# Two graph and expert layers on one core: second layer's last groups of 8 and 8 tiles, graph rows first, four places for gathered rows

**Trace summary.** How to read it: one execution, slowest core, us unless ns; L and a number is a source line. 1 busy time by engine, 2 the same in 40 slices (tenths; PEclk the granted TensorE clock), 3 DMA queues, 4 the chain that set the end, 5 groups by cost and what they waited for, 6 DMA issues and landing times. The chain is left out here.

```text
span 872.0 us, 10529 instructions
## 1 busy us (share of the span) xinstructions
PE 730.4 (84%) x2824; PEld 442.2 (51%) x2824; DVE 522.6 (60%) x1070; ACT 514.2 (59%) x525; POOL 393.0 (45%) x333
## 2 busy tenths in 40 slices
PE   6999999999977883999869977579989887989760
PEld 2444445544457772885434433245433377878650
DVE  5465545483735511668598998898977466113242
ACT  0075763275944450448799999967699643545330
POOL 2500002167811577465688510010588216776664
PEclk9999999999979995999979989889999998989885
DMA  9999999757983574787748856546971134778672
GB/s 351 402 422 425 426 424 422 318 170 244 344 292 109 152 228 129 212 232 237 266 156 280 300 185 206 188 145 197 308 263 36 37 113 144 234 223 249 187 232 62
DMA packets 87897, 208.07 MB, mean 239 GB/s; under 512 B 13216, under 2 KB 63936, under 8 KB 71584
## 3 DMA queue, kind: packets, MB, share of 16 engines
q1 hardware_dynamic: 61632, 159.36, 52.0%
q0 software_dynamic: 10512, 24.57, 8.5%
q10 hardware_dynamic: 15696, 23.47, 7.9%
HBM read 165.93 MB, written 41.42 MB: 238 GB/s over the span
## 5 line engine op out<-in xcount | busy, mean ns | idle before, releaser
L1254 PE MATMUL bank<-slot,XS 128*128 128x512 f32 x1024 | 460.9, 607 | 22.7 <-ACT slot L1111 12.7
L1254 PEld LDWEIGHTS bank<-slot,XS 128*128 128x128 f32 x1024 | 196.5, 196 | 264.7 <-issue 231.7
L1097 ACT ACTIVATE slot<-slot,tiny 128x2048 f32<-128x2048 f32 x64 | 127.6, 1993 | 118.0 <-DVE slot L612 118.0
L487 POOL DMA_INDIRECT xs_d<-XNR,sli x128 | 166.0, 1297 | 63.6 <-issue 37.4
L504 POOL DMA_INDIRECT AG<-ys_d,sli x128 | 161.2, 1259 | 59.4 <-issue 40.0
L617 DVE SCALAR_TENSOR_TENSOR slot<-slot 128x2048 f32<-128x2048 f32 x64 | 146.4, 2287 | 41.5 <-ACT slot L1099 41.5
L441 POOL TENSOR_TENSOR rs<-ve,nhalf 128x4 f32<-128x4 f32 (+1 forms) x29 | 39.0, 1345 | 276.8 <-DVE ve L568 276.7
L612 DVE SCALAR_TENSOR_TENSOR slot<-slot 128x2048 f32<-128x2048 f32 x64 | 146.2, 2284 | 22.6 <-PE bank L1254 22.6
L1123 ACT ACTIVATE hT<-bank,b1s 128x256 f32<-128x256 f32 x198 | 82.9, 470 | 110.2 <-PE bank L1367 110.2
L1111 ACT ACTIVATE slot<-slot,minus 128x2048 f32<-128x2048 f32 x64 | 127.3, 1988 | 1.4 <-DVE slot L617 1.4
L1367 PE MATMUL bank<-xT,w1x 128*128 128x256 f32 x396 | 112.3, 409 | 14.6 <-DMA w1x<-in_w1b 7.9
(11 more groups left out here) (116 smaller groups left out, 368.8 us busy)
## 6 DMA issues: line engine op xcount, KB each, us to landing
slot<-in_adj_t SPq DMA_DIRECT2D x105, 1024.0 KB, 6.7
xb<-xs_d ACTq DMA_DIRECT2D x99, 128.0 KB, 3.2
ys_d<-yb SPq DMA_DIRECT2D x99, 128.0 KB
sens_d<-slot ACTq DMA_DIRECT2D x10, 1024.0 KB, 9.0
slot<-sens_d SPq DMA_DIRECT2D x10, 1024.0 KB, 4.8
w1x<-in_w1b SPq DMA_DIRECT2D x53, 128.0 KB
xs_d<-yb POOLq DMA_DIRECT2D x2, 2944.0 KB, 17.6
w1x<-in_w1a SPq DMA_DIRECT2D x46, 128.0 KB
```

Of the source, the lines that this page charges most:

```text
L487: pool.indirect_dma_start(out=xs_d[BUF[g]], out_offset=bass.IndirectOffsetOnAxis(ap=sli[h][:, k, j:j + 1], axis=0), in_=XNR[:, j, :], in_o ...
L1097: nc.scalar.activation(v, v, ACT.Ln, bias=tiny[:, :]).then_inc(logged, 1)
L1254: ins = nc.tensor.matmul(bank[:, 4 * (p % 2) + b, :], XS[:, t, :], slots[s][:, b * BK:(b + 1) * BK], start=i == 0, stop=i == T - 1)
```

**Starting point.**

- median of 3 runs: 873.26 us
- the profiled execution's own time, its span: 873.71 us, 872.0 us
- TensorE busy, mean granted clock: 730.4 us (84%), 0.932
- VectorE, ScalarE, GpSimd busy: 522.6, 514.2, 393.0 us
- `send_rows` on GpSimd (L487): 128 DMAs, 166.0 us, 1297 ns each
- `fetch_results` on GpSimd (L504): 128 DMAs, 161.2 us, 1259 ns each
- from 845 to 860 us: TensorE 0.0 us busy, GpSimd 11.59 us

**Computes.**

```python
x = x + scale * ((adj @ ln(x)) + beta * ln(x)) @ kernel + bias   # scale = 1 / (rowsum(adj) + beta)
x = x + moe_gelu(ln(x))      # ln, gamma, beta; top 2 of 8; softmax of the two logits; 128 -> 256 -> 128
msg = ln(x) @ W + B
x = x + where(adj < 1, exp(-(1/adj - 1)**2 / 0.5), 0) @ msg
x = x + moe_relu(ln(x))      # top 2 of 8; 128 -> 256 -> 128
```

**Modification.** The second half of the second layer is cut in groups of 8 and 8 tiles (15 and 15 blocks). In groups 0 and 2 all four graph rows go ahead of the first block's rows on TensorE, and VectorE adds all four and takes two of the statistics ahead of block 0. Norm, turn, logits, `choose`, `ranks` and `place` come one block sooner (in layer two two blocks sooner for the routing). From the second layer on, gathered rows have four places, two of them in XNR, and `fetch_results` waits for additions that lie further back.

```diff
-    GROUPS = [(0, 0, HT), (1, 0, HT), (2, 0, HT), (3, 0, 12), (3, 12, 4)]
+    GROUPS = [(0, 0, HT), (1, 0, HT), (2, 0, HT), (3, 0, HT // 2), (3, HT // 2, HT // 2)]
...
+        YL = [v[:, s * BK * 2:(s + 1) * BK * 2].rearrange("p (k j d) -> p k j d", k=2, d=D)
+              for v in (AG, XNR[:, :, :].rearrange("p j d -> p (j d)")) for s in range(2)]
...
+        def gathered(n):
+            if n < 2 * NQ:
+                return n % 2, 128 * (n // 2 + 1)
+            s = n % 4
+            return s, 128 * ((NQ if s < 2 else 0) + (n - 2 * NQ) // 4 + 1)
...
-                if n >= 2:
+                s = gathered(n)[0]
+                if n >= 3 * NQ:
+                    pool.wait_ge(combined, 4 * (n - 3))
+                elif n >= 2 * NQ + 2:
+                    for e in range(NG):
+                        if HALF_OF[e] == 3:
+                            pool.wait_ge(x_sent[e], 16 * 2 * TILES[e])
+                elif n >= 2:
                     pool.wait_ge(combined, 4 * (n - 1))
... (VectorE, experts)
-                    add_graph(HALF_OF[g] + 1, 0)
-                    add_graph(HALF_OF[g] + 1, 1)
+                    h = HALF_OF[g] + 1
+                    add_graph(h, 0)
+                    add_graph(h, 1)
+                    front_stats(h, 0)
+                    add_graph(h, 2)
+                    front_stats(h, 1)
+                    add_graph(h, 3)
... (VectorE, beside_front)
                 if i < 2:
-                    add_graph(h, i + 2)
+                    front_stats(h, i + 2)
                 if i < 4:
-                    front_stats(h, i)
-                if 1 <= i < 5:
-                    normalise("F", h, i - 1)
-                if 3 <= i < 7:
-                    logit_out(h, i - 3)
-                if i == 6 and h == 1:
+                    normalise("F", h, i)
+                if 2 <= i < 6:
+                    logit_out(h, i - 2)
+                if i == 5 and h == 1:
                     choose(1)
-                if i == 8 and h == 1:
+                if i == 7 and h == 1:
                     place(1)
...
+                if i == 3 and h == 3:
+                    choose(3)
                 if i == 5 and h == 3:
-                    choose(3)
-                if i == 7 and h == 3:
                     place(3)
                     bias_rows(3)
                     gates(3)
                     choose(4)
-                if i == 9 and h == 3:
+                if i == 7 and h == 3:
                     place(4)
... (VectorE, beside_last)
-                if g == 3 and i in (8, 13, 18):
+                if g == 3 and i in (8, 13):
...
-                if g == 4 and i == 4:
-                    combine_first(2, 3)
-                    combine_second(2, 3)
-                if g == 4 and i == 9:
+                if g == 4 and i in (3, 8):
+                    combine_first(2, (i - 3) // 5 + 2)
+                    combine_second(2, (i - 3) // 5 + 2)
+                if g == 4 and i == 13:
                     combine_first(3, 0)
... (ScalarE, beside_front)
-                if i in (2, 3, 4, 5):
-                    columns_out("F", HALF_OF[g] + 1, i - 2)
+                if i in (1, 2, 3, 4):
+                    columns_out("F", HALF_OF[g] + 1, i - 1)
... (TensorE, experts)
                 if g in (0, 2):
-                    graph_rows(HALF_OF[g] + 1, 0)
+                    for q in range(NQ):
+                        graph_rows(HALF_OF[g] + 1, q)
                 rows_in(g, 0)
                 rows_in(g, 1)
...
-                    graph_rows(HALF_OF[g] + 1, 1)
...
-                if g in (0, 2):
-                    graph_rows(HALF_OF[g] + 1, 2)
... (TensorE, beside_front)
-                if i == 0:
-                    graph_rows(h, 3)
+                if i in (0, 1, 2, 3):
+                    turn("F", h, i)
                 if i in (1, 2, 3, 4):
-                    turn("F", h, i - 1)
-                if i in (2, 3, 4, 5):
-                    logits(h, i - 2)
-                if i == 7 and h == 1:
+                    logits(h, i - 1)
+                if i == 6 and h == 1:
                     ranks(1)
+                if i == 4 and h == 3:
+                    ranks(3)
                 if i == 6 and h == 3:
-                    ranks(3)
-                if i == 8 and h == 3:
                     ranks(4)
```

More of the change, by code:

```diff
@@ L124, in gnn_moe_two_layers @@
         zeros = yb[NY - 1][:, :, :].rearrange("p s d -> p (s d)")
-        YL = [AG[:, s * BK * 2:(s + 1) * BK * 2].rearrange("p (k j d) -> p k j d", k=2, d=D) for s in range(2)]
+        YL = [v[:, s * BK * 2:(s + 1) * BK * 2].rearrange("p (k j d) -> p k j d", k=2, d=D)
+              for v in (AG, XNR[:, :, :].rearrange("p j d -> p (j d)")) for s in range(2)]
         XL = [XNR[:, 4 * s:4 * s + 4, :] for s in range(2)]
@@ L251, in gnn_moe_two_layers @@
         y_sent = [sem(f"y_sent{s}") for s in range(NY)]
-        yl_in = [sem(f"yl_in{s}") for s in range(2)]
+        yl_in = [sem(f"yl_in{s}") for s in range(4)]
         first_add = sem("first_add")
@@ L504, in fetch_results @@
                         pool.indirect_dma_start(
-                            out=YL[n % 2][:, k, j, :], out_offset=None, in_=ys_d[BUF[g]],
+                            out=YL[s][:, k, j, :], out_offset=None, in_=ys_d[BUF[g]],
                             in_offset=bass.IndirectOffsetOnAxis(ap=sli[h][:, k, 4 * q + j:4 * q + j + 1], axis=0),
-                            bounds_check=ROOM[BUF[g]] * SL - 1, oob_is_err=False).then_inc(yl_in[n % 2], 16)
+                            bounds_check=ROOM[BUF[g]] * SL - 1, oob_is_err=False).then_inc(yl_in[s], 16)
             def fill(i):
@@ L815, in combine_first @@
                     dve.wait_ge(gates_done, group(g, q) + 1)
-                dve.wait_ge(yl_in[n % 2], 128 * (n // 2 + 1))
+                s, count = gathered(n)
+                dve.wait_ge(yl_in[s], count)
                 for j in range(4):
                     a = 4 * q + j
-                    nc.vector.scalar_tensor_tensor(xtile(g, a), YL[n % 2][:, 0, j, :], gate[g][:, 0, a:a + 1], xtile(g, a),
+                    nc.vector.scalar_tensor_tensor(xtile(g, a), YL[s][:, 0, j, :], gate[g][:, 0, a:a + 1], xtile(g, a),
                                                    ALU.mult, ALU.add).then_inc(first_add, 1)
@@ L826, in combine_second @@
                     dve.wait_ge(first_add, HT * g + a + 1)
-                    nc.vector.scalar_tensor_tensor(xtile(g, a), YL[n % 2][:, 1, j, :], gate[g][:, 1, a:a + 1], xtile(g, a),
+                    nc.vector.scalar_tensor_tensor(xtile(g, a), YL[gathered(n)[0]][:, 1, j, :], gate[g][:, 1, a:a + 1], xtile(g, a),
                                                    ALU.mult, ALU.add).then_inc(combined, 1)
```

**Estimate beforehand.** It took only waits that move the end to count: 873.3 - 5.5 (first layer) + 2.5 (second layer) + 3 (end) = 873.3 us, taken as 872.5. Range 867 to 878; chances 0.27 faster, 0.56 within 0.5%, 0.17 slower.

**Outcome.** New time over old: 1.0060, so slower.

The changed kernel takes 877.92 us (median of 10 runs, 874.09 to 881.29) where the kernel before takes 872.93 us (10 runs). The ratio is 1.0060, 95% interval 1.0041 to 1.0079: slower by 5 us. The profiled execution took 874.09 us, span 872.4 us.

The account below looks back on a forecast made before the run.

Parts of the forecast that it names:

- Second layer's front: Group 2's start: no scatter wait to win, four graph rows take about 5.5 us of block time; 2 to 4 us lost, likeliest 2.5.
- The turns: Second layer: the turns, which began at 703.91 us, were claimed not to start sooner.
- two blocks fewer done at the last ranks: Second layer: TensorE's wait of 4.32 us ahead of the last ranks stays, with two blocks fewer done by then.
- First layer: Wait of 15.59 us before group 1: first turn, scatter and group 1 about 5.5 us sooner, and that gain stays.
- End: After the last block: 16 gathers of 1.3 us now wait for the last group's last store; 3 us lost.
- Four places for gathered rows: Last groups: the four places only let GpSimd idle sooner, and the blocks stay 30; no term in the sum.
- first term: The first layer's gain of 5.5 us, which may be larger; for this 872.5 us was taken instead of 873.3.
- strongest way to a gain: First layer wins 8 us and the second layer's front loses nothing: 868 us.

**Why the prediction was wrong.**

It forecast 872.5 us, most likely within 0.5% of before; the kernel takes 877.92 us, ratio 1.0060, where the kernel before takes 872.93 us. The main cause of the slowdown is the new order of the second layer's front: with that part alone put back the kernel takes 872.31 us, ratio 0.9991, so it costs 5.3 to 6.0 us (the changed kernel was measured twice, with ratios 1.0052 and 1.0060). Two terms of the forecast's sum were mis-sized, and both in the same direction: this one was put at 2.5 us, and the gain in the first layer at 5.5 us where it is about 3.0.

**Second layer's front, forecast +2.5 us, measured +5.3 us.** This is the first step that failed. The forecast had the mechanism in the main: no wait behind it is there to win, and the four graph rows take about 5.5 us in which TensorE did blocks before. In the trace they take 5.54 us, from the first of them to the first block's rows, where that was 0.44 us. But the forecast took only 2.5 us of this as lost, as if 3 us would come back further on, and gave no place where they do. It put nothing for the clock either. The stretch from the block's rows to its last product is longer as well (6.51 us, 5.05 before), because two groups of products take 2.04 and 1.69 us where they took 1.10 and 1.03 us, 1.6 us together. What comes back is 1.2 us: from the block's last product to the group's last one it is 61.9 us, 63.1 before, as one graph row and a wait of 1.20 us for the norm no longer lie in it. So 5.10 + 1.46 - 1.2 leaves 5.4 us. The turns, forecast to start no sooner, start 2.8 us later (12.9 us behind the first graph rows, 10.2 before).

The other traces agree. From the first graph rows to the last product of the group it is 67.8 to 68.8 us in the five traces with the old order of this front, and 73.4 to 74.0 us in the three with the new one. The forecast also named two blocks fewer done at the last ranks (TensorE's counts for the routing). They are two fewer, 7 and not 9, but that by itself costs nothing that can be told: with the routing alone put back to its old block numbers the kernel takes 878.10 us, no less than the changed one. What it shows is the size of the loss: two blocks fewer, 4.0 us at 1.98 us each, and still the ranks come 0.8 us later behind the graph rows (38.5 us, 37.7 before).

The parts of the 5.4 us are read from traces; no run takes the lower clock or the waits away alone, and none parts the graph rows from the turns that come one block sooner.

In the graph rows TensorE is busy 2.53 of 5.50 us and the granted clock is still 0.96; in the 6.50 us behind them it is 0.51. In the kernel before, busy 4.14 of 5.50 us, it stays 1.00. The Trainium skill, page "TensorE: Matmul & The Clock Gate", section "What's actually happening", says that the clock is gated by how busy the engine has been, with only two levels; the trace agrees, with its 1.00 and 0.51.

**First layer, forecast -5.5 us, measured -3.0 us** (order in the first layer alone: 870.18 us, ratio 0.9966, interval 0.9939 to 0.9994; 3.8 us by the medians). This is the second step that failed, in size only. The chain was right: scatter sooner, group 1 sooner, and it stays to the end. From the first graph rows to the scatter 48.7 us became 44.7; the forecast read a first turn 5.5 us sooner, and it was 4.0 us sooner (17.5 us behind the graph rows, 21.5 before). The four graph rows don't run back to back but wait for an addition three times, 1.53 us each, 4.6 us in all, nearly as much as the two waits for loads (3.72 and 1.62 us) that they fill. Of the 4 us, another 0.9 us went between the scatter and group 1's first rows (45.7 us before, 46.6 after); the cause of that stays open. In the seven traces with this order group 1's first rows come 2.8 to 3.9 us sooner behind the graph rows than in the kernel before. The clock is no new cost here: the first products behind the graph rows take 2.05 us, and took 2.04 us in the kernel before.

**End, forecast +3 us, measured about +2 us.** The mechanism was right. In both kernels 16 gathers of 1.3 us stand behind the last block, and in the changed one they wait for its last store: the first starts 3.0 us after the last result is written to its buffer (840.68 to 843.70), where it started 0.2 us ahead of that time (843.43, 843.21). From the end of TensorE's last product to the start of the last gather it is 19.9 us in the two traces with groups of 12 and 4 and two places, and 22.7 to 23.0 us in all five with groups of 8 and 8. What the forecast had at nothing is that TensorE's part of the last groups is a little shorter with 8 and 8. From the end of group 2's last product to the end of the last one it is 76.4 us in the changed kernel, 79.5 before; but this length varies, 76.4 to 78.8 us in the five traces with 8 and 8 and 78.3 to 79.5 us in the three with 12 and 4, so the means differ by 1.3 us. With the second layer's front at its old order, groups of 8 and 8 with four places are 2.2 us slower than 12 and 4 with two (ratios 0.9991 and 0.9966), though these two intervals overlap. Why TensorE's part is shorter was not tried.

**Four places for gathered rows, forecast no gain with 8 and 8.** Right in kind: GpSimd is done at 830.0 us and stands 13.7 us. With 8 and 8 and two places in place of four, and the second layer's front put back, the kernel takes 873.80 us (ratio 0.9987 to 1.0037) against 872.31 us (0.9965 to 1.0016), so a gain of a few microseconds is neither shown nor excluded. What the places are worth shows with 12 and 4: that kernel takes 864.71 us, ratio 0.9888, 7.6 us less than with 8 and 8 at four places and 5.5 us less than 12 and 4 at two (9.0 and 6.8 us by the ratios), since only 8 gathers are left behind the last store.

With the measured terms the sum is 872.9 - 3.0 + 5.3 + 2.2 = 877.4 us, against 877.9 measured. These terms are steps from one measured kernel to the next, so they must add up to the whole; the sum tells their shares and is no check of them. The forecast's own sum was 873.3 us; its step down to 872.5, for a first term that may be larger, went the wrong way, as that term was smaller. It named a strongest way to a gain and none to a loss.

**What to carry to other kernels.**

Work that alternates between two engines is cheap only while the waiting engine has other work between its turns. Here putting all of it ahead paid in the first layer, where the engine waited for loads anyway (3.72 us and 1.62 us for the first rows) and a late result held the next stage (15.59 us); these two came together, and no run parts them. In the second layer, where neither was so, it cost its waits and the lower clock that followed them. Before splitting a last group evenly, count what the serial engine has left to do after the last block: here 8 gathers of 1.3 us or 16.

**What had not been expected of the hardware.**

The granted clock fell from 0.96 to 0.51 for 6.5 us behind four groups of transposes with waits of no more than 1.23 us between them, in which TensorE was busy 2.53 of 5.50 us. It was the same in the second trace of the changed kernel (0.96, then 0.51), and in the kernel with the late routing, where the stretch of 12.1 us from the first graph rows to the first block's last product has a mean of 0.72:

```profile
691.00:703.10 12.10, 7.70 (x31) 5.52 (x30) 7.36 (x35) 2.55 (x7) 3.13 (x3) 0.72 0.05 13
```

The fall doesn't always come at the same row. In the first layer, where TensorE waits 1.53 us between the graph rows, it came behind all four in five traces, at the fourth in one (2.06 us for 1.13) and at the third in one.
